# A decoder layer: the order of down tiles, first-factor products and rounding in its feed-forward stage, and the rows that the shuffle writes

### What is the reference?

```python
def fwht(x):                     # Walsh-Hadamard transform of the last axis, times 1/sqrt(n)
    ...
def act_quant(x):                # per token, 8 bits
    scale = 127.0 / jnp.clip(jnp.max(jnp.abs(x), axis=-1, keepdims=True), EPS)
    return jnp.clip(jnp.round(x * scale), -128.0, 127.0) / scale
def weight_quant(w):             # ternary
    scale = jnp.clip(jnp.mean(jnp.abs(w)), EPS)
    return jnp.clip(jnp.round(w / scale), -1.0, 1.0) * scale
def h_bitlinear(x, w):
    return jnp.einsum('bsh,oh->bso', act_quant(fwht(x)), weight_quant(w))
def ffn(x):                      # gate, up: 512 -> 2048; down: 2048 -> 512
    return h_bitlinear(silu(h_bitlinear(x, w_gate)) * h_bitlinear(x, w_up), w_down)
x = layernorm(x + attn(x))
x = layernorm(x + xattn(x, ctx))
x = layernorm(x + ffn(x))
```

### What was edited?

- Step tables: the first-factor product of a tile comes two steps behind it in every step; the down tiles start at steps 4, 7, 10 and 13, with a step between the end of one and the start of the next; the output projection's first tile stands at step 1.
- VectorE rounds tiles 0 and 2 of a batch, ScalarE 1 and 3 (before, the other way around).
- Down tiles 2 and 3 of batch 2 stand after the last first-factor products of batch 3, and batch 2 uses two banks.
- The last batch is scaled and rounded in halves of a tile; ScalarE rounds tile 2, VectorE the others; the final norm of a tile comes after the add of the next, with row buffers and statistics of their own.
- The shuffle writes tile i to partitions 4 apart, in a block of 32, and the rows of the constant matrix `I8_h16` are permuted to match.

```diff
+SPREAD = 4
+def spread_row(i):
+    return P // SPREAD * (i // SPREAD) + i % SPREAD
...
             def down_bank(b, t):
-                return psum[6 + t % 2] if b == NB - 1 else LOW
+                return psum[6 + t % 2] if b >= NB - 2 else LOW
...
-                sp.dma_start(hz[i::FK], y[g % YRING]).then_inc(turned_in(g % YRING), 16)
+                at = spread_row(i)
+                sp.dma_start(hz[at:at + SPREAD * (P // FK - 1) + 1:SPREAD], y[g % YRING]).then_inc(turned_in(g % YRING), 16)
...
+            def dve_half_scale(dve, t, part):
+                need(dve, "mul_sb", NB)
+                need(dve, "h2_sb", 8 * NB)
+                tile = half_of(hz, t, part)
+                did(dve.tensor_tensor(tile, tile, mul_row[:, token_tile(t)].unsqueeze(1).to_broadcast([P, FK // 2, P]),
+                                      ALU.mult), "scaled2")
+            def dve_half_q2(dve, t, part):
...
+                did(dve.tensor_scalar(half_of(q2_T, t, part), half_of(hz, t, part), MAGIC, -MAGIC, ALU.add, ALU.add), "q2_dve")
...
             def pe_down(pe, b, t, part):
                 i = 4 * b + t
                 if part == 0:
-                    need(pe, ("q2_ready", "q2_dve")[t % 2], 2 * b + t // 2 + 1)
-                    if b == NB - 1:
+                    if b < NB - 1:
+                        need(pe, ("q2_dve", "q2_ready")[t % 2], 2 * b + t // 2 + 1)
+                    if b >= NB - 2:
...
+                if b == NB - 1:
+                    need(pe, *half_made(t, part))
...
+            def row_home(i):
+                return (z3[:, i % 2, :], z3[:, i % 2, :], z[:], y4[:])[i % 4 if i >= 4 * (NB - 1) else i % 2]
...
-            DOWN_AT = {5: (0, 0), 6: (0, 1), 7: (1, 0), 8: (1, 1), 10: (2, 0), 11: (2, 1), 12: (3, 0), 13: (3, 1)}
-            DOWN_END = {i: t for i, (t, part) in DOWN_AT.items() if part}
-            O_AT = {2: 0, 5: 1, 8: 2, 11: 3}
+            DOWN_AT = {4: (0, 0), 5: (0, 1), 7: (1, 0), 8: (1, 1), 10: (2, 0), 11: (2, 1), 13: (3, 0), 14: (3, 1)}
+            O_AT = {1: 0, 5: 1, 8: 2, 11: 3}
...
-            H1_AT = {4: (0,), 5: (1,), 6: (2,), 7: (3,), 8: (4,), 9: (5,), 10: (6, 7), 11: (8,), 12: (9, 10), 13: (11,),
-                     14: (12,), 15: (13,)}
+            H1_AT = {i: (i - 2,) for i in range(2, FK)}
+            def down_at(b):
+                return {i: d for i, d in DOWN_AT.items() if b < NB - 1 or d[0] < 2}
...
@@ act_first
-                    if b and i in (3, 5):
+                    if b and i in (4, 6):
                         act_round2(act, b - 1, i - 3)
-                    if b and i in (4, 6):
+                    if b and i in (5, 7):
                         act_q2(act, b - 1, i - 4)
@@ dve_first
-                    if b and i in (4, 6):
+                    if b and i in (3, 5):
                         dve_q2(dve, b - 1, i - 3)
-                    if b and i - 1 in DOWN_END:
-                        dve_final(dve, b - 1, DOWN_END[i - 1])
+                    if b and down_end(b, i - 1) is not None:
+                        dve_final(dve, b - 1, down_end(b, i - 1))
...
                 dve_h(dve, b, FK - 1)
+                if b and b < NB - 1:
+                    dve_final_norm(dve, b - 1, KD - 1)
@@ vector, last batch
                     dve_first(dve, b)
+                    for t in (2, 3):
+                        dve_final(dve, b - 1, t)
+                        dve_final_norm(dve, b - 1, t)
                     for p in range(8):
                         dve_max(dve, b, p)
                     dve_quant2(dve, b)
-                    dve_scale2(dve, b, 0)
-                    dve_scale2(dve, b, 1)
-                    dve_q2(dve, b, 1)
-                    dve_scale2(dve, b, 2)
-                    dve_scale2(dve, b, 3)
-                    dve_q2(dve, b, 3)
+                    for t in range(KD):
+                        for part in range(2):
+                            dve_half_scale(dve, t, part)
+                            if t != ACT_TILE:
+                                dve_half_q2(dve, t, part)
                     for t in range(KD):
                         dve_final(dve, b, t)
-                        dve_final_norm(dve, b, t)
+                        if t:
+                            dve_final_norm(dve, b, t - 1)
+                    dve_final_norm(dve, b, KD - 1)
@@ tensor, last batch
                     pe_h1(pe, b, 14)
                     pe_h1(pe, b, 15)
+                    for t in (2, 3):
+                        pe_down(pe, b - 1, t, 0)
+                        pe_down(pe, b - 1, t, 1)
                     for p in range(8):
                         pe_h2(pe, b, p)
```

More of the change, by code:

```diff
@@ L1681, in decoder_layer @@
             mul_row = y4a
+            ACT_TILE, DVE_TILES = 2, (0, 1, 3)
             C1, C2 = float(D) ** -0.5, float(FF) ** -0.5
@@ L1986, in dve_q2, with half_of, half_made, act_half_round @@
                                       ALU.add), "q2_dve")
+            def half_of(a, t, part):
+                return a[:, 8 * part:8 * part + 8, token_tile(t)]
+            def half_made(t, part):
+                at = 2 * (NB - 1) + part + 1
+                return ("q2_ready", at) if t == ACT_TILE else ("q2_dve", at + 2 * DVE_TILES.index(t))
+            def dve_half_scale(dve, t, part):
[5 more added lines that the diff above has]
+            def dve_half_q2(dve, t, part):
+                need(dve, "scaled2", 4 * (NB - 1) + 2 * t + part + 1)
+                need(dve, "d_mm", 4 * (NB - 1))
+                need(dve, "n_done", 16)
+                did(dve.tensor_scalar(half_of(q2_T, t, part), half_of(hz, t, part), MAGIC, -MAGIC, ALU.add, ALU.add), "q2_dve")
+            def act_half_round(act, t, part):
+                need(act, "scaled2", 4 * (NB - 1) + 2 * t + part + 1)
+                did(act.activation(half_of(hz, t, part), half_of(hz, t, part), ACT.Identity, bias=magic[:]), "q2_round")
+            def act_half_q2(act, t, part):
+                need(act, "q2_round", 2 * (NB - 1) + part + 1)
+                need(act, "d_mm", 4 * (NB - 1))
+                need(act, "n_done", 16)
+                did(act.activation(half_of(q2_T, t, part), half_of(hz, t, part), ACT.Identity, bias=minus[:]), "q2_ready")
             def pe_down(pe, b, t, part):
@@ L2005, in pe_down, with row_stats @@
                     did(last, "d_mm")
+            def row_home(i):
+                return (z3[:, i % 2, :], z3[:, i % 2, :], z[:], y4[:])[i % 4 if i >= 4 * (NB - 1) else i % 2]
+            def row_stats(b, t):
+                i = 4 * b + t
+                return ((2, i), (0, 4 * NB), (1, 4 * NB), (2, i - 2))[t] if b == NB - 1 else (2, i)
             def dve_final(dve, b, t):
@@ L2009, in dve_final, with pool_final @@
                 need(dve, "d_mm", i + 1)
-                need(dve, f"stored{i % 2}", 16 * (i // 2))
-                did(dve.scalar_tensor_tensor(out=z3[:, i % 2, :], in0=down_bank(b, t), scalar=down_tok[:, t:t + 1],
+                if b < NB - 1 or t < 2:
+                    need(dve, f"stored{i % 2}", 16 * (i // 2))
+                did(dve.scalar_tensor_tensor(out=row_home(i), in0=down_bank(b, t), scalar=down_tok[:, t:t + 1],
                                              in1=x2[:, b % 2, t, :], op0=ALU.mult, op1=ALU.add), "d_read")
                 need(dve, "d_read", i + 1)
-                norm_sums(dve, z3[:, i % 2, :], 2)
+                norm_sums(dve, row_home(i), row_stats(b, t)[0])
             def dve_final_norm(dve, b, t):
-                i = 4 * b + t
-                norm_apply(dve, z3[:, i % 2, :], 2, i, "res")
+                slot, idx = row_stats(b, t)
+                norm_apply(dve, row_home(4 * b + t), slot, idx, "res")
+            def pool_final(pool, b, t):
+                slot, idx = row_stats(b, t)
+                pool_rstd(pool, slot, idx)
             out_rows = io["out"].rearrange("(i p) d -> i p d", p=P)
@@ L2023, in sp_store, with down_end @@
                 need(sp, "res", i + 1)
-                sp.dma_start(out_rows[i], z3[:, i % 2, :]).then_inc(E(f"stored{i % 2}"), 16)
-            DOWN_AT = {5: (0, 0), 6: (0, 1), 7: (1, 0), 8: (1, 1), 10: (2, 0), 11: (2, 1), 12: (3, 0), 13: (3, 1)}
-            DOWN_END = {i: t for i, (t, part) in DOWN_AT.items() if part}
-            O_AT = {2: 0, 5: 1, 8: 2, 11: 3}
+                sp.dma_start(out_rows[i], row_home(i)).then_inc(E(f"stored{i % 2}"), 16)
+            DOWN_AT = {4: (0, 0), 5: (0, 1), 7: (1, 0), 8: (1, 1), 10: (2, 0), 11: (2, 1), 13: (3, 0), 14: (3, 1)}
+            O_AT = {1: 0, 5: 1, 8: 2, 11: 3}
             TURN_AT = {4: 0, 7: 1, 10: 2, 13: 3}
             XM_AT = {14: 0, 15: 1}
-            H1_AT = {4: (0,), 5: (1,), 6: (2,), 7: (3,), 8: (4,), 9: (5,), 10: (6, 7), 11: (8,), 12: (9, 10), 13: (11,),
-                     14: (12,), 15: (13,)}
+            H1_AT = {i: (i - 2,) for i in range(2, FK)}
+            def down_at(b):
+                return {i: d for i, d in DOWN_AT.items() if b < NB - 1 or d[0] < 2}
```

(35 more changed lines are left out.)

### Where does the old version spend its time?

How to read it: one execution, slowest core, us unless ns; L and a number is a source line. 1 busy time by engine, 2 the same in 40 slices (tenths; PEclk the granted TensorE clock), 3 DMA queues, 4 the chain that set the end, 5 groups by cost and what they waited for, 6 DMA issues and landing times. The chain is left out here.

```text
span 1110.2 us, 13440 instructions
## 1 busy us (share of the span) xinstructions
PE 942.1 (85%) x4128; PEld 358.5 (32%) x4128; DVE 870.8 (78%) x1662; ACT 683.1 (62%) x1115; POOL 231.3 (21%) x248
## 2 busy tenths in 40 slices
PE   3567699999999999999898779888998798979665
PEld 1223322323222222222223434343434343434222
DVE  7997788899899999998975788578546865576347
ACT  3787598888898889876665433274227432554252
POOL 4203411222223231233002331310114000500000
PEclk9788899999999999999899989998999899999988
DMA  8955755666666666564233314300432033103501
GB/s 325 371 199 215 230 154 173 192 192 192 193 192 192 175 179 190 176 194 136 87 107 126 119 29 86 100 14 12 94 72 89 1 74 78 40 0 69 115 6 38
DMA packets 90685, 145.00 MB, mean 131 GB/s; under 512 B 12340, under 2 KB 52148, under 8 KB 89079
## 3 DMA queue, kind: packets, MB, share of 16 engines
q1 hardware_dynamic: 90614, 144.16, 43.2%
HBM read 84.75 MB, written 42.21 MB: 114 GB/s over the span
## 5 line engine op out<-in xcount | busy, mean ns | idle before, releaser
L395 DVE TENSOR_REDUCE neg_max<-banks 128x1 f32<-128x512 f32 x512 | 327.9, 682 | 36.7 <-PE banks L367 32.8
L1389 ACT ACTIVATE probs<-banks 128x512 f32<-128x512 f32 x512 | 276.9, 605 | 76.8 <-PE banks L1292 76.1
L1841 PE MATMUL banks<-q_T,f_int_all 128*128 128x512 bf16 x512 | 128.0, 394 | 15.5 <-DVE h_ring L1862 11.3
L1306 PE MATMUL banks<-probs,v_st 128*32 128x512 f32 x1024 | 138.4, 613 | 0.6 <-ACT probs L1389 0.6
L367 PE MATMUL banks<-attn_T,x_T 96*128 96x512 bf16 x256 | 99.2, 396 | 19.7 <-DVE neg_max L395 13.1
L1188 POOL TENSOR_TENSOR rstd<-vare,half 128x1 f32<-128x1 f32 x48 | 28.5, 593 | 409.5 <-DVE vare L1180 409.5
L1856 ACT ACTIVATE h_ring<-h_ring 128x512 f32<-128x512 f32 x64 | 40.3, 630 | 103.8 <-DVE h_ring L1851 103.8
L367 PE MATMUL banks<-k_st,q_st 96*128 96x512 bf16 x256 | 98.8, 386 | 6.4 <-DVE neg_max L395 6.2
L1292 PE MATMUL banks<-q_st,k_st 99*128 99x512 bf16 x256 | 96.0, 382 | 5.0 <-DMA q_st<-nm_T 3.0
L1292 PE MATMUL banks<-x_T,attn_T 99*128 99x512 bf16 x256 | 98.4, 384 | 0.4 <-DMA x_T<-nm_T 0.3
L1851 DVE TENSOR_TENSOR h_ring<-banks,gate_row 128x512 f32<-128x512 f32 x64 | 44.1, 689 | 58.2 <-PE banks L1841 57.5
(11 more groups left out here) (276 smaller groups left out, 1560.8 us busy)
## 6 DMA issues: line engine op xcount, KB each, us to landing
f_int_all<-in_ffn_dram SPq DMA_DIRECT2D x24, 512.0 KB, 7.6
qk_parts<-parts SPq DMA_DIRECT2D x32, 384.0 KB, 2.6
woT<-in_ffn_dram SPq DMA_DIRECT2D x24, 512.0 KB, 6.5
qk_parts<-parts SPq DMA_DIRECT2D x32, 256.0 KB, 2.9
pv_rows<-pv_z SPq DMA_DIRECT2D x32, 256.0 KB, 5.3
hz<-h_turned SPq DMA_DIRECT2D x32, 256.0 KB
x_T<-qk_parts SPq DMA_DIRECT2D x16, 384.0 KB, 4.0
attn_T<-qk_parts SPq DMA_DIRECT2D x16, 384.0 KB, 5.1
```

The costliest lines, as they stand in the source:

```text
L395: dve.tensor_reduce(neg_max[:, g.h, tile:tile + 1], s_bank[(16 * g.n + tile) % SB], AX.X, ALU.max, negate=True).then_inc(max_done, 1)
L1306: last = pe.matmul(pv_bank[32 * j:32 * j + 32, :], v_st[g.v][:, kt].rearrange("p h d -> p (h d)")[:, (HD + 1) * head:(HD + 1) * head + 2 * ...
L1389: act.activation(probs[ktp][:, j, i, :], st_bank[(16 * g.n + 2 * w + i) % STB], ACT.Exp).then_inc(exp_done, 2)
L1841: last = pe.matmul(bank, f_int[w][:, k * FF + ch.start:k * FF + ch.stop], q1_T[:, k, :], start=k == 0, stop=k == KD - 1)
```

### How long did it take before?

| | |
|---|---|
| median of 3 runs | 1110.14 us (1103.01 to 1110.55) |
| profiled execution | 1112.11 us, span 1110.2 us |
| mean granted TensorE clock | 0.952 |
| PE busy | 942.1 us (85%) |
| DVE busy | 870.8 us (78%) |
| ACT busy | 683.1 us (62%) |
| POOL busy | 231.3 us (21%) |
| chain that ended last: PE / DVE / issue / ACT / DMA | 27% / 6% / 6% / 3% / 3% |
| PE banks L2002 (down) x256 | 62.1 us busy, 17.0 us idle before |
| PE banks L1903 (second factor) x128 | 63.1 us busy, 15.1 us idle before |

### Did it help?

Faster: a run takes 1.7% less time than it did.

The changed kernel takes 1090.28 us (median of 4 runs, 1086.8 to 1091.73), the kernel before 1108.35 us (median of 4, 1103.01 to 1110.55). The ratio is 0.9834, 95% interval 0.9802 to 0.9867, so about 18 us faster. The profiled execution of the changed kernel took 1086.8 us (span 1084.9), that of before 1112.11 (span 1110.2): the two traces stand 25 us apart, more than the medians.

A forecast was written before the change was run, and what follows sets the result against it. TensorE was taken as nearly full in the feed-forward stage, leaving its idle time, slow clock and last batch's tail to win. 9 + 2 + 4.6 + 8 - 4 + 2 = 21.6 us; 1110.1 - 21 = 1089 us, range 1079 to 1099.

The forecast's parts named there:

- the turn of the last batch: Before the last batch's second factor: filling PE's wait gains 9 us, the warm clock 2 us.
- the rounding in halves: Last batch, first scaling to first down product (6.4 us): half scalings and half roundings on VectorE gain 4.6 us.
- the terms of the step tables: Batches' steps: 8 us gained on down tiles, 4 lost at the residual add, perhaps 2 gained by earlier first-factor products.
- two down tiles filling PE's 9.06 us wait: Last batch, before second-factor products: two batch 2 down tiles, 3.9 us each, fill the shuffle wait; gain 9 us.
- the warm clock: First second-factor pairs of the last batch no longer run at the low clock after the wait; gain 2 us.
- the new rows would bring the landing to 3 to 5 us after the last issue: Last batch's shuffle: rows 4 apart raise the rate; landing after last issue falls from 8 to 3 to 5 us.
- PE keeps the pace: Last batch's tail: DVE needs about 13 us for all halves, no longer than PE's 15.3, so PE sets the pace.
- down tiles that no longer wait for the bank's reader: Batches 1 to 3: new spacing leaves a step between down tiles, removing most of 9.0 us idle; gain 8 us.
- a later residual add: Last down tile's add now precedes the residual add releasing L1172's second product: 4 us lost over two batches.
- earlier first-factor products: First-factor products placed earlier in the batch fill perhaps 2 us of PE's idle time.
- The strongest way to a slower kernel: Shuffle rows 4 apart halve its rate: 5 us each, 80 us a batch, some 30 us late four times, near 1205 us.

### Why the prediction of 1089 us was right in its total, and which steps were wrong

**Outcome.** Forecast: 1089 us, range 1079 to 1099, faster, reckoned from 1110.1 us before the change (three runs; 1108.35 with a fourth). Measured: 1090.28 us against 1108.35, ratio 0.9834 (0.9802 to 0.9867). The gain forecast was 21 us, the one measured 18; two traces laid beside each other show 25. In those traces the turn of the last batch gave about 5 us more than its term, the rounding in halves about 6 less, and batches 0 to 2 about 5 more than the terms of the step tables. That these errors nearly cancel is luck, and so is part of the rest, as the traces stand 7 us further apart than the medians.

**Main cause.** The shuffle's new rows, which raised its rate from about 103 to about 190 GB/s, and the two down tiles of batch 2 deferred into the wait behind it. With the old rows alone put back the kernel took 1101.56 us, with the tiles alone put back 1097.88, with both put back 1104.3 (ratio 0.998): together about 16 of the 18 us. The rows come first: deferring the tiles gains something only once the shuffle is fast. From the first gate product to the second factor the last batch took 74.1 us with neither, 74.2 with the tiles deferred alone, 67.2 with the new rows alone, 60.7 with both.

**How the shuffle sets the end of that stretch.** With rows 16 partitions apart, back-to-back shuffles moved at 97 to 105 GB/s, 2.5 us for 256 KB. With those rows put back and the tiles still deferred, the first was issued at 999.15 us and the last landed at 1043.1: 16 shuffles and four stores, 5.2 MB in 44 us, 119 GB/s, without a hole. What PE did meanwhile could not bring the second factor forward, only a faster shuffle or an earlier first one. In the kernel before, the queue did stand nearly empty twice (near 1025 and 1035 us), but from 1037 us to the landing at 1056.4 it moved 2.3 MB, 119 GB/s, in the same way. With rows 4 apart the slices of back-to-back shuffles show 180 to 199 GB/s, and the last shuffle landed 3.8 us after its issue ended (1040.6 to 1044.4, in the run with the two tiles put back). The busy share of the DMA engines was about half at both rates, so it is not that more of them worked. The Trainium skill ("SBUF — State Buffer", section "Door 1: The DMA port swizzle") gives the port of a partition by its bits 2 to 4 and 6, at about 27 GB/s a port; by that rule eight partitions 16 apart reach 4 ports (estimate 109 GB/s) and eight partitions 4 apart in a block of 32 reach 8 (estimate 218 GB/s). The trace agrees with the first closely and stays 9 to 17% below the second. That the ports are the reason is the rule's account; the runs show the rate at these two sets of partitions and no other.

**The turn of the last batch: mechanism half right, size too small.** The prediction put 9 us on two down tiles filling PE's 9.06 us wait, with the rate as a help, and 2 us on the warm clock: 11. The pair of traces gives 13.6 + 2.1 = 15.7, but the 13.6 also hold some 3 us of shorter waits in the batch's steps (6.8 us before, 3.6 after). The failed step is the reading of the wait: it was taken for the latency of the last transfer, 8 us from its issue, which PE's work can cover. It was the end of a backlog: the last four shuffles were issued within 5.4 us, and each needs 2.5 us to move. With the old rows, PE simply waited 13.35 us with the tiles deferred, against 11.92 with the tiles in the steps. That the new rows would bring the landing to 3 to 5 us after the last issue was right (3.8 us). The warm clock was right: the stretch from second factor to scaling took 24.2 us where PE came warm, and 26.3 to 26.6 in the kernel before and in the runs with a wait of 5 us or more ahead of it; over its first 8 us the granted clock was 1.00 and 0.63 to 0.70.

**Rounding in halves, 4.6 us forecast: no gain in the traces.** The first down product did come 2.1 us after the first scaling instead of 6.4, 4.3 us sooner (the forecast's own 6.4 less 1.7 is 4.7, not 4.6). The step that failed is "PE keeps the pace". DVE needed 13.5 us for the halves, as reckoned, but the add that frees tile 0's bank stood behind all of them in its list, so PE waited 3.64 us before tile 2, and its 64 products took 17.3 us in place of 15.3, at a granted clock of 0.81 to 0.83 and not 0.91. From scaling to end it was 28.9 us (27.2 to 30.2 in five traces with halves), before 27.4; with whole tiles again 28.4, at 1091.26 us and a ratio (0.9863) that can't be told from the change's. The timed runs alone would not exclude the 4.6 us; the traces do. With that one add moved ahead of the last two halves the wait fell to 1.5 us, the stretch to 25.6 and the time to 1083.17 us (ratio 0.9761), 8 us less with some 6 us of uncertainty.

**The step tables, 6 us forecast (8 us for down tiles that no longer wait for the bank's reader, 4 lost to a later residual add, 2 for earlier first-factor products): near in sum, wrong in its terms.** In batches 1 and 2 the traces show 8 us when the tables alone differ. The down tiles' idle time there fell by 1.9 us (6.5 to 4.6) and not by the two thirds of 8 that were due: the wait for the bank's reader went, and the first tile, one step earlier, now waits for its rounding (4.6 us). The longer wait on the residual add was real: 5.1 to 7.8 us, 2.7 where 4 was said. What made up for it was not in the sum: the transposes behind the output projection lost a 3.2 us wait and gate and up products 2.3. In the last batch the tables gave nothing (60.0 us with the old, 60.7 with the new). The timed ratios, 0.9839 with the old tables (1092.45 us) and 0.9834 with the new, don't resolve any of this, so how much the tables save in time stays open.

**The strongest way to a slower kernel** was said to be that rows 4 apart halve the shuffle's rate, near 1205 us. Its own terms, 30 us late four times, would have given 1230. The rate rose by about 1.8 times instead, and outside the last batch the rows changed nothing: the first half of batches 0 to 2 took 79.7, 89.0 and 89.0 us with the old ones, 78.9, 89.6 and 89.5 with the new.

### What carries over to other kernels?

Before work is moved into a wait for a DMA, add up the bytes from the first issue to the landing, stores included, and look for slices in which nothing moves: if there are none, the queue sets the end, and only its rate or an earlier start helps. The set of destination partitions can set that rate: here the same 256 KB into eight partitions took little over half the time with the partitions 4 apart and not 16. When a step is cut into halves to start its consumer sooner, look at what else stands behind them in the producer's list; an add that frees the consumer's bank belongs ahead of the last halves.

### What did the hardware show that was not expected?

- Destination rows alone changed the shuffle's rate from 97 to 105 GB/s to 180 to 199 GB/s, for the same bytes and the same eight partitions in number.
- The backlog can hide: the last shuffle landed 19 us after its issue with the old rows and deferred tiles (1024.1 to 1043.1 us), while SyncE itself had long gone on.
- The same 32 down products at the very end, behind a wait of 2.9 to 3.6 us, took 7.08 us in two profiled runs, 8.77 in two and 9.99 in one, at a mean granted clock of 1.00, 0.81 and 0.70 over them. The stretch from scaling to end was 27.2 and 27.3, 28.9 twice, and 30.2 us in these runs, so single profiles can differ by 3 us by that alone.
